# Contiguous rows for x and out, two DMA queues for the first loads, and another order of the first products

## The chip, the cores and the metric

The kernel runs on the eight NeuronCores of one Trainium2 chip. Core b computes batch b alone; nothing is exchanged between cores. The metric is the device time of the slowest core in microseconds. Before the change the median of three runs is 62.42 us (62.34 to 63.34).

## What is computed

Each core has one sequence x of 1024 rows and 128 columns, 32-bit floats, and one conditioning vector c. The reference, cut to what matters:

```python
mod = (silu(c) @ wmod)                 # six rows of 128: sa, ca, ga, sb, cb, gb
ga, gb = sign * max(abs, 0.25)         # the two gates, kept away from zero
h = layernorm(x) * (1 + ca) + sa
x = x + ga * causal_attention(h)       # q, k, v with biases, scale 1/sqrt(128)
h = layernorm(x) * (1 + cb) + sb
y = square(relu(h @ W_fc.T)) @ W_proj.T
x = x + gb * spikes(y) / 5             # five steps of a leaky integrator, count of spikes
```

## The kernel before

The 1024 rows are eight tiles of 128, and tile t holds rows 128t to 128t+127. In the on-chip buffer x_in a partition p holds row p of every tile. Tiles go in pairs: a chunk is two tiles, so there are chunks 0 to 3. Each chunk of x is one load (load_x, L274), and each finished part of the output is one store (L279). There are six parts: tiles 0, 1, 4 and 5 alone, tiles 2 and 3 together, and tiles 6 and 7 together. In memory x and out are [1024, 128], so a partition's share of a chunk is two separate runs of 512 bytes.

All engines follow orders written out by hand, and the order on one engine is strict: an instruction that waits holds up all behind it. TensorE starts with 21 products on constants (warm_up, L353). Its products then write to a ring of four banks called work. WORK_ORDER (L120) gives each product a number and by that a bank, and a product waits until the product four places ahead of it has been read (work_bank, L343). The first products are:

- M (q_weight, L377): the product of Wq and Wk. ScalarE scales it and splits it in two (scale_m, L588 and L590).
- MODA (modulation_a, L357, four instructions): the scale and shift columns for the first layer norm, read by VectorE (L754, L755).
- MODB (modulation_b, L357, eight instructions): scale and shift for the second layer norm and the two gates. VectorE reads them (L760 to L769) and then builds two diagonal matrices of the gates (gate_diagonals, L776 and L778).
- T1 c (t1, L411): the transposes of chunk c of the normalised x, called z1. ScalarE scales them into the keys (key_high_part, L617 and L620).
- QBIAS (L385, L386): the bias column of the queries. It needs the scaled M (m_step) and MODA.
- VALUE (value_weight, L393): Wv times the diagonal of the first gate. It needs diag_ga of L778. Behind it come the queries, the values, the scores and the rest.

VectorE computes the layer norm sums of a chunk (statistics1, L788 to L795) as soon as the chunk has landed. GpSimd makes the reciprocal deviation (L992) and, for chunk 0, a shift (L998). ScalarE then makes z1 of chunk 0 (L627), VectorE that of the other chunks (normalise1, L804). VectorE's order at the start is: sums of chunk 0, the rest of silu, sums of chunk 1, MODA, sums of chunk 2, z1 of chunk 1, MODB, the low part of M (m_low_part, L782), the gate diagonals, z1 of chunk 2, sums of chunk 3.

The loads are issued on two queues. SP's queue carries x of chunk 0, the columns (c and two biases, 12 bytes per partition), the first two of the six modulation weights (128 KB), x of chunk 1, the other four modulation weights (256 KB), x of chunks 2 and 3, Wv, W_fc and W_proj. ScalarE's own queue carries Wq and Wk in one load (128 KB), which it issues ahead of its first computation.

The kernel is built by build, called from kernel, which also lays out the inputs on the host.

Of the kernel before, what the change touches and what calls it, by code (L numbers as in the profile page):

```python
# [5 lines left out]
F32 = mybir.dt.float32  # L6
# [40 lines left out]
def build(nc, x, columns, w_mod, w_qk, wv, w_fc_t, w_proj_t, out):  # L47
# [13 lines left out]

    T, D = x.shape
    P = 128
    assert D == P and T % 512 == 0
    NT = T // P
    F = w_fc_t.shape[1]
    NF = F // P
    BANK = 512  # L70
# [12 lines left out]
    QK_SCALE = float(D) ** -0.5  # L83
    thetas = spike_thresholds()
    SHIFTA, SCALEA, GATEA, SHIFTB, SCALEB, GATEB = range(6)

    x_v = x.rearrange("(t p) d -> p t d", p=P)
    out_v = out.rearrange("(t p) d -> p t d", p=P)

    def tiles(c):  # L90
        first, n = CHUNKS[c]
# [9 lines left out]
    def rows(c):  # L101
        first, n = CHUNKS[c]
        return slice(first, first + n)
# [5 lines left out]
    def part_rows(o):  # L109
        first, n = PARTS[o]  # L110
        return slice(first, first + n)
# [6 lines left out]


    WORK_ORDER = [  # L120
# [16 lines left out]
    with ctx:  # L137
# [133 lines left out]
        @block.sync  # L271
        def _(sp):
            def load_x(c):
                sp.dma_start(x_in[:, rows(c), :], x_v[:, rows(c), :]).then_inc(x_loaded[c], 16)  # L274

            def store(o):

                sp.wait_ge(output_step[o], counted(o) + 2)
                sp.dma_start(out_v[:, part_rows(o), :], y_out[:, part_rows(o), :]).then_inc(stored, 16)  # L279

            load_x(0)
            sp.dma_start(columns_sb[:, :], columns).then_inc(columns_loaded, 16)
            sp.dma_start(wmod_sb[:, 0:2 * D], w_mod[:, 0:2 * D]).then_inc(mod_a_loaded, 16)
            load_x(1)
            sp.dma_start(wmod_sb[:, 2 * D:], w_mod[:, 2 * D:]).then_inc(mod_b_loaded, 16)
            for c in range(2, NC):
                load_x(c)
            sp.dma_start(wv_sb[:, :], wv).then_inc(v_loaded, 16)
            sp.dma_start(wfc_sb[:, :], w_fc_t).then_inc(fc_loaded, 16)
            sp.dma_start(wproj_sb[:, :, :], w_proj_t).then_inc(proj_loaded, 16)  # L290
            store(1)
            store(4)
            store(0)
            store(3)
            store(2)
            store(5)

            sp.wait_ge(stored, 16 * NO)

        @block.tensor  # L300
        def _(pe):
# [48 lines left out]
            def warm_up(n):  # L350

                for _ in range(n):
                    mm(scores[:, BLOCKS - 1, 0:2 * P], warm[:, 0:P], warm[:, :], start=True, stop=True)  # L353
# [6 lines left out]
            def modulation_a():  # L360

                dst = work_bank(("MODA",))
                pe.wait_ge(silu_step, 4)
                pe.wait_ge(mod_a_loaded, 16)
                columns_of(dst, (SCALEA, SHIFTA))
# [7 lines left out]
            def q_weight():  # L373

                dst = work_bank(("M",))
                pe.wait_ge(qk_loaded, 16)
                mm(dst[:, 0:D], wq_sb, wk_sb, start=True, stop=True).then_inc(work_ready, 1)  # L377

            def q_bias_column():

                dst = work_bank(("QBIAS",))
                pe.wait_ge(mod_step, 2)
                pe.wait_ge(m_step, 1)
                pe.wait_ge(qbias_step, 1)
                mm(dst[:, 0:1], m_sb[:, :], shift_ab[:, 0:1], start=True, stop=False)  # L385
                mm(dst[:, 0:1], wk_sb, bq_s[:, :], start=False, stop=True).then_inc(work_ready, 1)  # L386
# [18 lines left out]
            def t1(c):  # L405

                dst = work_bank(("T1", c))
                pe.wait_ge(const_step, 8)
                pe.wait_ge(z1_ready[c], len(tiles(c)))
                for i, t in enumerate(tiles(c)):  # L410
                    last = nc.tensor.transpose(dst[:, i * P:(i + 1) * P], z1[:, t, :], ident[:, :])  # L411
                last.then_inc(work_ready, 1)
# [86 lines left out]
                last.then_inc(work_ready, 1)  # L499

            warm_up(21)
            q_weight()
            modulation_a()
            modulation_b()
            t1(0)
            q_bias_column()
            t1(1)
            value_weight()
            query(0)
            t1(2)  # L510
# [57 lines left out]
        def _(act):  # L568
# [6 lines left out]
            def silu_exp():  # L575
                act.wait_ge(columns_loaded, 16)
                nc.scalar.activation(silu_den[:, :], c_sb, ACT.Exp, scale=-1.0).then_inc(silu_step, 1)
# [8 lines left out]
            def scale_m():  # L586
                src = ready(("M",))
                nc.scalar.activation(m_sb[:, :], src[:, 0:D], ACT.Copy, scale=QK_SCALE).then_inc(m_step, 1)  # L588
                act.wait_ge(m_step, 1)
                nc.scalar.activation(m_h[:, :], m_sb[:, :], ACT.Copy).then_inc(m_step, 1)  # L590

            def scale_bq():
                act.wait_ge(columns_loaded, 16)
                nc.scalar.activation(bq_s[:, :], bq_sb, ACT.Copy, scale=QK_SCALE).then_inc(qbias_step, 1)
# [19 lines left out]
            def key_high_part(c):  # L614
                src = ready(("T1", c))
                act.wait_ge(mod_step, 1)
                nc.scalar.activation(key_h[:, cols(c)], src[:, 0:width(c)], ACT.Copy, scale=scale_ab[:, 0:1])\  # L617
                    .then_inc(key_high[c], 1)
                if c in POOL_SPLIT:
                    nc.scalar.activation(key[:, cols(c)], src[:, 0:width(c)], ACT.Copy, scale=scale_ab[:, 0:1])\  # L620
                        .then_inc(key_joined[c], 1)
# [56 lines left out]
            def copy_current(o):  # L678
                src = ready(("DN", o))
                nc.scalar.activation(current[:, part_rows(o), :].rearrange("p t d -> p (t d)"),  # L680
                                     src[:, 0:PARTS[o][1] * P], ACT.Copy).then_inc(current_ready[o], 1)

            act.dma_start(wqk_sb[:, :, :], w_qk).then_inc(qk_loaded, 16)
            silu_exp()
            normalise1(0)
            scale_bq()
            scale_m()
            widen()
            key_high_part(0)
            copy_q_bias()  # L690
            split_wfc()
            key_high_part(1)
            copy_value()
            q_high_part(0)
            key_high_part(2)
# [40 lines left out]
        def _(dve):  # L736
# [43 lines left out]
            def m_low_part():  # L780
                dve.wait_ge(m_step, 2)
                v.tensor_tensor(m_l[:, :], m_sb[:, :], plain(m_h[:, :]), ALU.subtract).then_inc(m_step, 1)  # L782
# [18 lines left out]
            def normalise1(c):  # L801
                dve.wait_ge(rstd1_ready[c], 1)
                for t in tiles(c):
                    v.tensor_scalar(z1[:, t, :], x_in[:, t, :], mv1[:, t, 0:1], rstd1[:, t:t + 1],  # L804
                                    ALU.subtract, ALU.mult).then_inc(z1_ready[c], 1)
# [94 lines left out]
            modulation_a()  # L900
            statistics1(2)
            normalise1(1)
            modulation_b()
            m_low_part()
            gate_diagonals()
            normalise1(2)
            statistics1(3)
# [195 lines left out]
```

## Time and profile before

| what | before |
|---|---|
| median of three runs | 62.42 us (62.34 to 63.34) |
| profiled execution, span of the slowest core | 59.6 us (core 7) |
| profiled execution, spans of all cores | 57.3 to 59.6 us |
| TensorE busy | 49.7 us, 83% of the span |
| VectorE, ScalarE, GpSimd busy | 42.9, 30.1, 25.3 us |
| read from and written to memory | 1.64 MB and 0.52 MB |

The span goes from the first to the last instruction of a core. No time of its own is listed for the profiled execution besides the spans, so its span stands beside the median of the runs, which is 2.8 us longer. An engine is busy while it executes; an idle stretch is put down to what ended it. The chain of work that ended last is followed back from the last instruction: 46% of it is TensorE, 30% VectorE and 10% the load of x.

### The profile page before, as it was taken

The page shows a single profiled execution, that of the slowest core. Times are in us where ns is not written, and L with a number is a line of the kernel's source. Part 1 is how long each engine was busy: PE and PEld are TensorE (multiplying, and loading weights), DVE is VectorE, ACT ScalarE, POOL GpSimd, SP SyncE. Part 2 cuts the span into 40 slices and gives each one's busy share as a digit, 9 for nine tenths or more (in the row PEclk, how much of TensorE's full clock was granted, in tenths as well). Part 3 has the DMA queues.
Part 4 walks back from the last instruction along what each step waited for, and adds up shares of the span by engine and source line. Part 5 has one row for each costly group of instructions (what it writes and reads, how often), then busy time and mean ns, then how long its engine had stood idle before and what let it go on. Part 6 is the DMA issues. An engine that isn't in the chain of part 4 may idle for free.

```text
span 59.6 us, 1126 instructions; the slowest of 8 cores (57.3 to 59.6 us)
## 1 busy us (share of the span) xinstructions
PE 49.7 (83%) x355; PEld 45.6 (77%) x355; DVE 42.9 (72%) x143; ACT 30.1 (51%) x70; POOL 25.3 (42%) x48
## 2 busy tenths in 40 slices
PE   4999479659999999999999999999999999960000
PEld 3668379359999879889799898999999999940000
DVE  0026608997414896998899978566999999999940
ACT  2600741937558747846955786009879287000000
POOL 5506231754500720000299454802901248889900
PEclk9999999999999999999999999999999999999995
DMA  0579793000000000000000000000000000022022
GB/s 0 136 155 122 224 315 142 7 0 0 0 0 0 0 11 0 11 0 0 0 0 0 0 0 0 11 0 0 0 0 0 0 0 17 0 88 84 4 88 88
DMA packets 3222, 2.24 MB, mean 38 GB/s; under 512 B 400, under 2 KB 2832, under 8 KB 3216
## 3 DMA queue, kind: packets, MB, share of 16 engines
q1 hardware_dynamic: 3072, 2.03, 13.0%
q10 hardware_dynamic: 144, 0.13, 0.9%
q8 instruction: 3, 0.05, 0.3%
q14 instruction: 3, 0.02, 0.2%
HBM read 1.64 MB, written 0.52 MB: 36 GB/s over the span
## 4 chain that ended last, share of the span: by engine, by line
PE 46%; DVE 30%; DMA 10%; SPq 4%; issue 3%; ACT 3%
PE work L465 14%; DMA x_in<-x 10%; DVE spikes L871 8%; PE work L442 7%; DVE act L878 7%; PE work L452 4%; PE scores L306 4%; PE scores L308 4%; PE scores L307 4%; DVE spikes L867 3%; DVE more_spikes L871 3%; DVE more_spikes L867 2%; SPq L274 1%; DVE gated L893 1%; PE work L393 1%
## 5 line engine op out<-in xcount | busy, mean ns | idle before, releaser
L465 PE MATMUL work<-values,probs_t 128*128 128x128 f32 x72 | 9.0, 277 | 0.1
L465 PEld LDWEIGHTS work<-values,probs_t 128*128 128x128 f32 x72 | 8.4, 192 | 0.3 <-issue 0.3
L497 PE MATMUL work<-wproj_sb,act 128*128 128x128 f32 x64 | 7.8, 275 | 0.0
L1003 POOL TENSOR_TENSOR rstd<-var,minus_half 128x2 f32<-128x2 f32 x4 | 3.2, 808 | 10.1 <-DVE var L795 10.1
L497 PEld LDWEIGHTS work<-wproj_sb,act 128*128 128x128 f32 x64 | 7.5, 191 | 0.0
L639 ACT ACTIVATE probs<-scores,neg_max 128x128 f32<-128x128 f32 (+7 forms) x8 | 5.9, 742 | 2.9 <-DVE neg_max L814 2.9
L788 DVE BATCH_NORM_STATS2 stats<-x_in 128x6 f32<-128x128 f32 x8 | 1.9, 283 | 6.8 <-DMA x_in<-x 6.8
L814 DVE TENSOR_REDUCE neg_max<-scores 128x1 f32<-128x128 f32 (+7 forms) x8 | 5.9, 748 | 0.8 <-PE scores L436 0.8
L1015 POOL TENSOR_TENSOR h_l<-h,h_h 128x256 fp32r<-128x256 f32 x4 | 2.9, 730 | 5.9 <-ACT h L661 5.9
L353 PE MATMUL scores<-const-bfloat16-1.0 128*128 128x256 bf16 x21 | 4.6, 415 | 0.8 <-PEq L1096 0.8
L667 ACT ACTIVATE relu<-work 128x512 f32<-128x512 f32 x8 | 4.7, 597 | 1.1 <-PE work L308 0.8
L442 PE MATMUL work<-ident,probs 128*128 128x128 f32 x36 | 5.2, 275 | 0.0
L1009 POOL TENSOR_TENSOR key_l<-key,key_h 128x256 fp32r<-128x256 f32 x4 | 3.0, 746 | 4.9 <-ACT key L620 4.9
L849 DVE TENSOR_SCALAR z<-x,mv,rstd 128x128 f32<-128x128 f32 x8 | 4.3, 578 | 1.0 <-POOL rstd L1003 1.0
L306 PE MATMUL work<-h_h,wfc_h 128*128 128x256 f32 x16 | 4.8, 301 | 0.0
L306 PE MATMUL scores<-key_h,q_h 128*128 128x512 f32 (+2 forms) x12 | 4.7, 390 | 0.0
L992 POOL TENSOR_TENSOR rstd<-var,minus_half 128x2 f32<-128x2 f32 x4 | 2.8, 702 | 4.3 <-DVE var L795 4.3
L307 PE MATMUL work<-h_h,wfc_l 128*128 128x256 f32 x16 | 4.5, 279 | 0.0
L308 PE MATMUL work<-h_l,wfc_h 128*128 128x256 f32 x16 | 4.5, 279 | 0.0
L353 PEld LDWEIGHTS scores<-const-bfloat16-1.0 128*128 128x128 bf16 x21 | 2.9, 143 | 2.0 <-issue 0.7
L646 ACT ACTIVATE probs_t<-work 128x512 f32<-128x512 f32 (+2 forms) x7 | 3.4, 520 | 1.9 <-PE work L442 1.9
L878 DVE TENSOR_TENSOR act<-relu 128x512 f32<-128x512 f32 x6 | 4.1, 718 | 0.5 <-ACT relu L667 0.5
(115 smaller groups left out, 130.2 us busy)
## 6 DMA issues: line engine op xcount, KB each, us to landing
x_in<-x SPq DMA_DIRECT2D x4, 128.0 KB, 5.0
wmod_sb<-w_mod SPq DMA_DIRECT2D x1, 256.0 KB, 5.1
wfc_sb<-w_fc_t SPq DMA_DIRECT2D x1, 256.0 KB, 5.7
wproj_sb<-w_proj_t SPq DMA_DIRECT2D x1, 256.0 KB, 5.9
out<-y_out SPq DMA_DIRECT2D x4, 64.0 KB, 1.6
out<-y_out SPq DMA_DIRECT2D x2, 128.0 KB, 1.8
wqk_sb<-w_qk ACTq DMA_DIRECT2D x1, 128.0 KB, 3.2
wmod_sb<-w_mod SPq DMA_DIRECT2D x1, 128.0 KB, 3.5
```

Source lines behind the costliest of these rows:

```text
L306: mm(dst, a_h, b_h, start=start, stop=False)
L307: mm(dst, a_l, b_h, start=False, stop=False)
L308: return mm(dst, a_h, b_l, start=False, stop=stop)
L353: mm(scores[:, BLOCKS - 1, 0:2 * P], warm[:, 0:P], warm[:, :], start=True, stop=True)
L442: last = nc.tensor.transpose(dst[:, (kt % BLOCKS) * P:(kt % BLOCKS + 1) * P], probs[t][:, kt * P:(kt + 1) * P], ident[:, :])
L465: last = mm(dst[:, 0:D], probs_t[t][:, kt, :], values[:, kt, :], start=kt == 0, stop=kt == t)
L497: last = mm(dst[:, i * P:(i + 1) * P], act2[c][:, j, own], wproj_sb[:, j, :], start=j == 0, stop=j == NF - 1)
L639: nc.scalar.activation(probs[t][:, :], score_bank(t)[:, 0:(t + 1) * P], ACT.Exp, bias=neg_max[:, t:t + 1], accum_out=row_sum[:, t:t + 1])\
L667: nc.scalar.activation(relu[c][:, u * n:(u + 1) * n, :].rearrange("p j t -> p (j t)"), src[:, 0:n * width(c)], ACT.Relu).then_inc(relu_rea ...
L814: v.reduce_max(neg_max[:, t:t + 1], score_bank(t)[:, 0:(t + 1) * P], AX.X, negate=True)\
L871: v.scalar_tensor_tensor(count[:, own, :], src, thetas[n], count[:, own, :], ALU.is_gt, ALU.add).then_inc(output_step[o], 1)
L878: v.tensor_tensor(act2[c][:, own, :], relu[c][:, own, :], relu[c][:, own, :], ALU.mult)\
```

## The change

x arrives as [128, 8, 128] (partition, tile, column), transposed on the host, and out leaves in the same form; so a partition's share of a chunk of x is one run of 1024 bytes, and so is that of an output part of two tiles. An output part of one tile is still one run of 512 bytes per partition. SP's queue now carries the four chunks of x first and then Wv, W_fc and W_proj. ScalarE's queue carries the columns, the first two modulation weights, Wq and Wk, and the other four modulation weights. TensorE's order becomes MODA, T1 0, M, T1 1, QBIAS, MODB, VALUE, and the banks follow it. ScalarE makes the keys of chunk 0 ahead of scaling M, and those of chunk 1 ahead of copying the bias column. VectorE makes the low part of M ahead of reading MODB.

```diff
--- before.py
+++ after.py
@@ -61,10 +61,9 @@
 
 
 
-    T, D = x.shape
-    P = 128
-    assert D == P and T % 512 == 0
-    NT = T // P
+    P, NT, D = x.shape
+    assert D == P and NT % 4 == 0
+    T = NT * P
     F = w_fc_t.shape[1]
     NF = F // P
     BANK = 512
@@ -84,9 +83,6 @@
     thetas = spike_thresholds()
     SHIFTA, SCALEA, GATEA, SHIFTB, SCALEB, GATEB = range(6)
 
-    x_v = x.rearrange("(t p) d -> p t d", p=P)
-    out_v = out.rearrange("(t p) d -> p t d", p=P)
-
     def tiles(c):
         first, n = CHUNKS[c]
         return range(first, first + n)
@@ -118,7 +114,7 @@
 
 
     WORK_ORDER = [
-        ("M",), ("MODA",), ("MODB",), ("T1", 0), ("QBIAS",), ("T1", 1), ("VALUE",), ("Q", 0), ("T1", 2), ("V", 0),
+        ("MODA",), ("T1", 0), ("M",), ("T1", 1), ("QBIAS",), ("MODB",), ("VALUE",), ("Q", 0), ("T1", 2), ("V", 0),
         ("ROWS",), ("Q", 1), ("V", 2), ("T1", 3), ("Q", 2), ("V", 1), ("PT", 0, 0), ("V", 3), ("A", 0),
         ("PT", 2, 0), ("PT", 1, 0), ("Q", 3), ("PT", 3, 0), ("A", 1), ("PT", 4, 1), ("PT", 4, 0), ("PT", 5, 0),
         ("PT", 5, 1), ("A", 4), ("A", 5), ("PT", 6, 0), ("PT", 7, 1), ("PT", 7, 0), ("PT", 6, 1), ("T2", 0),
@@ -271,20 +267,17 @@
         @block.sync
         def _(sp):
             def load_x(c):
-                sp.dma_start(x_in[:, rows(c), :], x_v[:, rows(c), :]).then_inc(x_loaded[c], 16)
+                sp.dma_start(x_in[:, rows(c), :], x[:, rows(c), :]).then_inc(x_loaded[c], 16)
 
             def store(o):
 
                 sp.wait_ge(output_step[o], counted(o) + 2)
-                sp.dma_start(out_v[:, part_rows(o), :], y_out[:, part_rows(o), :]).then_inc(stored, 16)
+                sp.dma_start(out[:, part_rows(o), :], y_out[:, part_rows(o), :]).then_inc(stored, 16)
 
             load_x(0)
-            sp.dma_start(columns_sb[:, :], columns).then_inc(columns_loaded, 16)
-            sp.dma_start(wmod_sb[:, 0:2 * D], w_mod[:, 0:2 * D]).then_inc(mod_a_loaded, 16)
             load_x(1)
-            sp.dma_start(wmod_sb[:, 2 * D:], w_mod[:, 2 * D:]).then_inc(mod_b_loaded, 16)
-            for c in range(2, NC):
-                load_x(c)
+            load_x(2)
+            load_x(3)
             sp.dma_start(wv_sb[:, :], wv).then_inc(v_loaded, 16)
             sp.dma_start(wfc_sb[:, :], w_fc_t).then_inc(fc_loaded, 16)
             sp.dma_start(wproj_sb[:, :, :], w_proj_t).then_inc(proj_loaded, 16)
@@ -499,12 +492,12 @@
                 last.then_inc(work_ready, 1)
 
             warm_up(21)
+            modulation_a()
+            t1(0)
             q_weight()
-            modulation_a()
+            t1(1)
+            q_bias_column()
             modulation_b()
-            t1(0)
-            q_bias_column()
-            t1(1)
             value_weight()
             query(0)
             t1(2)
@@ -680,16 +673,19 @@
                 nc.scalar.activation(current[:, part_rows(o), :].rearrange("p t d -> p (t d)"),
                                      src[:, 0:PARTS[o][1] * P], ACT.Copy).then_inc(current_ready[o], 1)
 
+            act.dma_start(columns_sb[:, :], columns).then_inc(columns_loaded, 16)
+            act.dma_start(wmod_sb[:, 0:2 * D], w_mod[:, 0:2 * D]).then_inc(mod_a_loaded, 16)
             act.dma_start(wqk_sb[:, :, :], w_qk).then_inc(qk_loaded, 16)
+            act.dma_start(wmod_sb[:, 2 * D:], w_mod[:, 2 * D:]).then_inc(mod_b_loaded, 16)
             silu_exp()
             normalise1(0)
             scale_bq()
+            key_high_part(0)
             scale_m()
             widen()
-            key_high_part(0)
+            key_high_part(1)
             copy_q_bias()
             split_wfc()
-            key_high_part(1)
             copy_value()
             q_high_part(0)
             key_high_part(2)
@@ -900,8 +896,8 @@
             modulation_a()
             statistics1(2)
             normalise1(1)
+            m_low_part()
             modulation_b()
-            m_low_part()
             gate_diagonals()
             normalise1(2)
             statistics1(3)
@@ -1092,11 +1088,11 @@
     in_maps = []
     for b in range(CORES):
         columns = np.stack([get("L0_c")[b], get("L0_attn_bq"), get("L0_attn_bv")], axis=1)
-        in_maps.append({k: np.ascontiguousarray(a) for k, a in {"x": x[b], "columns": columns, **shared}.items()})
+        in_maps.append({k: np.ascontiguousarray(a) for k, a in {"x": x[b].reshape(x.shape[1] // 128, 128, d).transpose(1, 0, 2), "columns": columns, **shared}.items()})
     nc = _bacc.Bacc("TRN2", target_bir_lowering=False, num_devices=CORES)
     args = [nc.dram_tensor(k, in_maps[0][k].shape, mybir.dt.from_np(in_maps[0][k].dtype), kind="ExternalInput").ap()
             for k in ("x", "columns", "w_mod", "w_qk", "wv", "w_fc_t", "w_proj_t")]
-    args.append(nc.dram_tensor("out", x.shape[1:], F32, kind="ExternalOutput").ap())
+    args.append(nc.dram_tensor("out", in_maps[0]["x"].shape, F32, kind="ExternalOutput").ap())
     build(nc, *args)
     results = _run(nc, in_maps, core_ids=list(range(CORES))).results
-    return np.stack([r["out"] for r in results])
+    return np.stack([r["out"].transpose(1, 0, 2).reshape(x.shape[1:]) for r in results])
```

## Rows read from the trace of the kernel before

**Rows 1.** Span and mean granted clock of the slowest core.

```profile
core 7: 59.6 us, clock 0.986
```

**Rows 2.** The chain that ended last, core 7: start us, us, what.

```profile
3.20 5.96 DMA x_in<-x
...
12.61 0.76 PE work L393 x2
13.37 0.21 PE work L306
...
17.25 0.12 PE scores L307
```

**Rows 3.** Timeline of VectorE, core 7: start us, us, line, operation, out<-in [idle before].

```profile
4.14 0.49 DVE L788 BATCH_NORM_STATS2 stats<-x_in 128x6 f32<-128x128 f32 x2 [4.14 <-DMA x_in<-x]
...
10.00 0.60 DVE L804 TENSOR_SCALAR z<-x_in,mv,rstd 128x128 f32<-128x128 f32 x2
10.51 0.15 DVE L760 TENSOR_SCALAR scale_ab<-work 128x1 f32<-128x1 f32 x1
...
11.15 0.16 DVE L769 SCALAR_TENSOR_TENSOR gate_ab<-gate_sign,gate_size 128x2 f32<-128x2 f32 x1
...
12.19 0.27 DVE L778 TENSOR_SCALAR diag_ga<-ident,gate_ab 128x128 f32<-128x128 f32 x1
```

**Rows 4.** Timeline of TensorE, core 7, before VALUE.

```profile
5.20 0.63 PE L377 MATMUL work<-wqk_sb 128*128 128x128 f32 x2
5.62 0.94 PE L357 MATMUL work<-silu,wmod_sb 128*128 128x1 f32 x4
7.78 1.87 PE L357 MATMUL work<-silu,wmod_sb 128*128 128x1 f32 x8 [1.23 <-DMA wmod_sb<-w_mod]
9.51 0.67 PE L411 MATMUL work<-ident,z 128*128 128x128 f32 x2
9.97 0.43 PE L385 MATMUL work<-shift_ab,m_sb 128*128 128x1 f32 x2
...
10.74 0.66 PE L411 MATMUL work<-ident,z 128*128 128x128 f32 x2
```

**Rows 5.** DMA issues: KB each and us from issue to landing.

```profile
out<-y_out SPq DMA_DIRECT2D x2, 128.0 KB, 1.8
wqk_sb<-w_qk ACTq DMA_DIRECT2D x1, 128.0 KB, 3.2
```

**Rows 6.** Windows of core 7: length, busy by engine, PEclk, DMA share, GB/s.

```profile
2.50:3.00 0.50, 0.50 (x4) 0.37 (x3) 0.00 (x0) 0.00 (x0) 0.00 (x0) 1.00 0.98 305
...
8.50:9.00 0.50, 0.50 (x4) 0.50 (x3) 0.00 (x0) 0.00 (x0) 0.00 (x0) 1.00 0.96 343
```

**Rows 7.** Timeline of ScalarE, core 7.

```profile
1.18 1.28 ACT L577 ACT_TABLE_LOAD   x1 [1.18 <-PEq L1096]
...
6.28 0.88 ACT L627 ACTIVATE z<-x_in,shift,rstd 128x128 f32<-128x128 f32 x2 [1.74 <-POOL shift L998]
...
7.16 0.25 ACT L588 ACTIVATE m_sb<-work 128x128 f32<-128x128 f32 x1
...
10.22 0.47 ACT L617 ACTIVATE key_h<-work,scale_ab 128x256 fp32r<-128x256 f32 x1 [2.07 <-PE work L411]
```

**Rows 8.** Timeline of VectorE, core 2: the landings of chunks 0 and 2.

```profile
3.57 0.49 DVE L788 BATCH_NORM_STATS2 stats<-x_in 128x6 f32<-128x128 f32 x2 [3.57 <-DMA x_in<-x]
...
7.66 0.49 DVE L788 BATCH_NORM_STATS2 stats<-x_in 128x6 f32<-128x128 f32 x2 [0.62 <-DMA x_in<-x]
```

**Rows 9.** Timeline of TensorE, core 2: VALUE.

```profile
10.69 0.77 PE L393 MATMUL work<-diag_ga,wv_sb 128*128 128x128 f32 x2
```

**Rows 10.** Timeline of TensorE, core 3: MODB at the full clock.

```profile
7.53 1.05 PE L357 MATMUL work<-silu,wmod_sb 128*128 128x1 f32 x8 [0.56 <-DMA wmod_sb<-w_mod]
```

**Rows 11.** One window of core 0, the same columns.

```profile
12.00:17.00 5.00, 4.94 (x23) 4.88 (x24) 2.50 (x10) 3.02 (x8) 2.17 (x3) 0.50 0.00 0
```

**Rows 12.** The same window of core 2.

```profile
12.00:17.00 5.00, 5.00 (x40) 4.91 (x38) 2.57 (x8) 3.68 (x11) 2.11 (x3) 0.83 0.00 0
```


## The prediction

> **What bounds the kernel now.** I read the spans of the cores first, then the chain that ended last, then the timelines of the first 17 us. The slowest core takes 59.6 us [rows 1]. In its chain [rows 2] the reader is to see two stretches. From 12.61 us, where VALUE starts, the first part of the chain is TensorE product after TensorE product. Everything in that part and behind it is the same work in the same order after the change. Ahead of it the chain is a load: chunk 2 of x, from its issue at 3.20 to its landing at 9.16. TensorE's own work ahead of VALUE (M, MODA, MODB, two transposes, QBIAS [rows 4]) has long gaps. So the start of VALUE, which I call V, carries the end of the kernel with it, and the question is where V goes. It is 12.61 on core 7.
>
> Why chunk 2 counts today: VectorE must do the sums of chunk 2 (from 9.16) and z1 of chunk 1 before it reads MODB at 10.51 [rows 3], although MODB's last product ended at 9.65 [rows 4]. Then come the reading of MODB, the low part of M and the gate diagonals, of which diag_ga ends at 12.46 and releases VALUE. So V = landing of chunk 2 + 3.45. On core 2 chunk 2 lands at 7.66 [rows 8] and V is 10.69 [rows 9], 3.03 later, which fits.
>
> **The change part by part.**
>
> *The new order makes one long chain.* T1 0 moves ahead of MODB, and MODB behind QBIAS, which waits for the scaled M, which ScalarE now makes behind the keys of chunk 0. Counted from the landing of chunk 0:
>
> - to the end of z1 of chunk 0: sums start at 4.14 [rows 3] and z1 ends at 6.28 + 0.88 = 7.16 [rows 7], so 3.02 us;
> - T1 0 to the first key instruction: 10.22 - 9.51 = 0.71 [rows 4, 7];
> - two key instructions of 0.47 that overlap a little, taken as 0.75, and m_sb, 0.25 [rows 7]: 1.00;
> - QBIAS: 10.74 - 9.97 = 0.77 [rows 4];
> - MODB, eight instructions: 1.87 [rows 4];
> - VectorE from MODB's end to the end of gate_ab: 11.15 + 0.16 - 10.51 = 0.80; the two diagonals of 0.27, taken as 0.50 with overlap; release of VALUE 12.61 - 12.46 = 0.15 [rows 2, 3]: 1.45.
>
> The sum is 3.02 + 0.71 + 1.00 + 0.77 + 1.87 + 1.45 = 8.82. M itself (0.63) lies beside ScalarE's key work and costs nothing. If that cover were gone, it would add at most 0.63. The low part of M moves ahead of MODB's reading, where VectorE is idle for MODB's 1.87 us. What waits behind the new waits on TensorE is all of VALUE and later, and that is counted, since V is counted.
>
> *When chunk 0 lands.* Today 4.14 [rows 3]. It is 256 runs of 512 bytes, beside the load of Wq and Wk. After the change it is 128 runs of 1024 bytes, beside the tiny columns. The nearest row is the load of Wq and Wk, which has exactly the new shape and lands 3.2 us after its issue at the same moment [rows 5], at about 3.9. It shares the engines with a full load, where the new one shares them with 1.5 KB and the start of the next ones. The bounds are 3.0 (0.57 under core 2's 3.57 of rows 8, as much as the better sharing could give) and 4.14 (no gain). I take 3.5.
>
> How much of that is the longer runs? With the 512-byte runs of x in the window, the engines moved 305 GB/s at a busy share of 0.98; with runs of 2048 bytes alone 343 GB/s at 0.96 [rows 6]. That is 311 against 357 at full share, so the runs of x gain under 15% of about 0.5 us. The Trainium skill, "DMA: Bandwidth & Descriptors", section Specifications, has 512 bytes as the least transfer for line rate, which speaks against any gain from this part. By that rule the longer runs are worth nothing, and the trace nearly agrees. What may move chunk 0 is its company.
>
> So V = 3.5 + 8.82 = 12.3, against 12.61: 0.3 us earlier on core 7.
>
> *Chunk 2 is now third on its queue.* It is still needed: T1 1 stands ahead of QBIAS and needs z1 of chunk 1, which VectorE makes behind the sums of chunk 2. From landing to the end of that z1 it is 10.60 - 9.16 = 1.44 [rows 2, 3], and then T1 1 takes about 0.46 (9.97 - 9.51, [rows 4]). So V is also at least the landing of chunk 2 + 1.44 + 0.46 + 0.77 + 1.87 + 1.45 = + 5.99. This binds if chunk 2 lands after 6.3. Today some 900 KB are issued up to and with chunk 2, and it lands at 9.16. After the change 384 KB of x precede its end on its own queue, and if the other queue moves as many runs beside it, some 640 KB in all. Taking the transfers to begin at about 2.0 (an estimate: landing of the first load at 3.9 less its transfer and its tail), 7.2 us times 640/900 gives 7.1, the late bound. The early bound is the x alone, 2.0 + 7.2 x 384/900 = 5.1. I take 6.2, since x no longer queues behind the modulation weights, whose second load lands only at 7.78 [rows 4]. Then it just doesn't bind.
>
> *ScalarE issues four loads instead of one.* Its table load of 1.28 us starts after the issue, at 1.18 [rows 7]. Three more issues of some 0.45 us put its end at 3.8, and the exponential of the columns at about 3.9. Silu is finished on VectorE behind the sums of chunk 0, which end no earlier than 4.2. Cost on the path: nothing; if chunk 0 landed at 3.0, up to 0.2. MODA then starts when the warm-up ends, at 5.20 [rows 4], in place of M.
>
> *Stores.* The last store, 128 KB, takes 1.8 us [rows 5] and is at the end of the path. It halves its number of runs. By the ratio of rows 6 I take 0.1 off; the bounds are 0 and 0.2.
>
> *TensorE's clock.* V is not all. Behind V the same kind of product advances by 0.21 us at 13.37 and by 0.12 at 17.25 [rows 2], the two levels of 1.2 and 2.4 GHz. Every us in the low level loses 0.43 us. When the clock rises differs by core: in the window from 12 to 17 us core 0 has a granted clock of 0.50, core 2 one of 0.83 [rows 11, 12]. After the change TensorE idles some 1.4 us just ahead of VALUE, as today (1.2 us), and its work on core 2 and the like no longer runs on from T1 1 into VALUE. I put 0.1 us on this for the slowest core, between -0.5 (work is denser before, the clock holds) and +0.6.
>
> Sum for the slowest core: -0.3 - 0.1 + 0.1 = -0.3, that is a span of 59.3. The part around the span, 62.42 - 59.6 = 2.8, stays. This gives 62.1; I say 62.2, because cores like core 2, with V at 10.69 now and about 3.0 + 8.82 = 11.8 then, get slower and give the maximum over eight cores more candidates. A difference of under 2% (1.25 us) is about what a measurement of this kernel can't tell from no change.
>
> **The rivals.**
>
> 1. *Chunk 2 lands late (slower).* Two queues share the same engines, so the modulation weights, Wq and Wk run beside x and take half the rate. At 7.1 the second chain gives V = 13.1, +0.5, so 62.9 less the store, 62.8; at 7.6 it is 63.3; from 7.9 on, the kernel is more than 2% slower, and at 9.16 it would be 65. For it: the late bound above. Against: core 2 has it at 7.66 already with more ahead of it [rows 8]. The Trainium skill, same page, section "Issuing engines are not separate DMA queues", says that loads of all issuing engines run on the same 16 engines and interleave; that is this rival's ground, and no row of before shows two long loads side by side. Chance 0.20, half of it beyond 2%.
>
> 2. *The high clock holds through MODB (faster).* On core 3 MODB takes 1.05 instead of 1.87 [rows 10]. With TensorE busier between 5 and 9 us that could be so on all slow cores. MODB gives back 0.82, T1 0 and QBIAS about 0.45, so V = 11.0: 60.8. Against: TensorE still idles about half of the time between 6 and 9 us. Chance 0.17.
>
> 3. *Chunk 0 lands where it did.* By the rule on 512 bytes, and if the company of the load doesn't matter, it stays at 4.14. Then V = 12.96: 62.7. Chance 0.15.
>
> My forecast, 62.2 with its own range of 61.7 to 62.6, has 0.48.
>
> **How the numbers follow.** Faster by over 2% (under 61.2) is rival 2: 0.17. Slower by over 2% (over 63.7) is half of rival 1: 0.10. The rest is 0.73. The range starts at rival 2's time, 60.8, which leaves some 0.06 below it, and ends at 63.4, which takes rival 3 and the nearer half of rival 1 and leaves out about 0.12.
>
> **What would show each step.** In the profile after: chunk 0 lands near 3.5, and VectorE's first sums start there; the third sums start before 6.3; TensorE starts T1 0 near 6.5, QBIAS near 8.3, MODB near 9.0, and idles until VALUE near 12.3. VectorE reads MODB right at its end, and diag_ga releases VALUE. What would make it wrong: MODB of 1.05 us on the slowest core (rival 2), T1 1 waiting for z1 of chunk 1 (rival 1), MODB waiting for its weights, or a granted clock that rises much later or earlier than about 17 us.

## The result: 3% slower, and outside the range

The kernel after takes 64.31 us (median of four runs, 63.54 to 64.58), the kernel before 62.38 us. The ratio is 1.032, with an interval of 1.025 to 1.038. I had forecast 62.2 with a range of 60.8 to 63.4, and gave 0.10 to "slower by over 2%".

The ratio of this section and all below is taken from undisturbed runs alone, so it need not equal the quotient of the medians. The profiled execution of after took 64.58 us.

**The profile after.** First the spans and the granted clock by core:

```profile
core 0: 59.5 us, clock 0.985
core 1: 62.7 us, clock 0.859
...
core 4: 61.5 us, clock 0.900
```

The slowest core has 62.7 us where it had 59.6 [rows 1], 3.1 more, while the medians are only 1.9 apart. The two profiled executions are not alike: the time of after's is 1.9 us above its longest span (64.58 against 62.7), and in every other run below the two are 1.8 to 1.9 apart. So the profiled execution of before took about 61.5 us (an estimate, 59.6 + 1.9), some 0.9 less than its median. What the two profiles differ by is more than the change costs as a rule.

The records of the clock are not complete either. Core 0 here and core 7 before [rows 1] have 0.985 and 0.986, yet MODB takes 1.84 and 1.87 us on them [rows 4], as on the cores whose windows show 0.50, and 1.05 at the full clock [rows 10]. On these two cores the level is read from the times of the products; why the records differ stays open.

The slowest core's chain that ended last, in order of time (start us, us, what):

```profile
1.63 7.54 DMA x_in<-x
9.20 0.48 DVE stats L784 x2
10.10 0.52 DVE z L800 x2
10.76 0.66 PE work L404 x2
11.63 0.43 PE work L379 x2
12.06 1.72 PE work L350 x8
15.36 0.77 PE work L386 x2
```

The reader is to see the same load of chunk 2 as before [rows 2], landing at 9.17 although it was issued 1.6 us earlier. And behind it stands a longer chain than before: the sums, z1 of chunk 1, T1 1 (L404), QBIAS (L379), MODB (L350), and only then VALUE (L386), at 15.36 where it was 12.61. That is 2.75 of the 3.1 us. The other 0.35 us lies behind VALUE, where the rest of the span is 47.34 instead of 46.99. By the steps of its products the clock rose near 21.1 us, 5.7 behind VALUE, where it had risen near 17.1, 4.5 behind it. TensorE's timeline on this core shows who waited for what:

```profile
5.88 0.58 PE L350 MATMUL work<-silu,wmod_sb 128*128 128x1 f32 x4 [1.07 <-DMA wmod_sb<-w_mod]
6.96 0.41 PE L404 MATMUL work<-ident,z 128*128 128x128 f32 x2 [0.50 <-ACT z L620]
9.41 0.80 PE L370 MATMUL work<-wqk_sb 128*128 128x128 f32 x2 [2.04 <-DMA wqk_sb<-w_qk]
10.76 0.66 PE L404 MATMUL work<-ident,z 128*128 128x128 f32 x2 [0.55 <-DVE z L800]
11.21 0.42 PE L378 MATMUL work<-shift_ab,m_sb 128*128 128x1 f32 x2
...
11.92 1.84 PE L350 MATMUL work<-silu,wmod_sb 128*128 128x1 f32 x8
15.36 0.77 PE L386 MATMUL work<-diag_ga,wv_sb 128*128 128x128 f32 x2 [1.59 <-DVE diag_ga L774]
```

Against [rows 4], M (L370) moved from 5.20 to 9.41, since Wq and Wk landed only then. MODB moved from 7.78 to 11.92. T1 0 is earlier by 2.5 us, and nothing came of it. M did not decide on this core either: T1 1 stood 0.55 us idle behind it, for the z1 of chunk 1 that VectorE makes behind the sums of chunk 2.

Core 4 is the second slowest, and there it is another load. VectorE and TensorE on core 4:

```profile
8.04 0.84 PE L350 MATMUL work<-silu,wmod_sb 128*128 128x1 f32 x4 [2.87 <-DMA wmod_sb<-w_mod]
```

```profile
8.92 0.16 DVE L750 TENSOR_SCALAR scale_ab<-work 128x1 f32<-128x1 f32 x1 [0.93 <-PE work L350]
9.06 0.47 DVE L784 BATCH_NORM_STATS2 stats<-x_in 128x6 f32<-128x128 f32 x2
```

MODA waited 2.87 us for its weights. VectorE must read MODA ahead of the sums of chunk 2, so these start at 9.06 without waiting for the load of chunk 2 at all, and VALUE is at 15.21. Over the eight cores VALUE starts at 12.87, 15.36, 14.64, 13.14, 15.21, 13.41, 14.23 and 12.96.

The issues on core 1 tell the same of the loads (KB each, us from issue to landing):

```profile
wmod_sb<-w_mod ACTq DMA_DIRECT2D x1, 256.0 KB, 8.1
...
wmod_sb<-w_mod ACTq DMA_DIRECT2D x1, 128.0 KB, 4.6
wqk_sb<-w_qk ACTq DMA_DIRECT2D x1, 128.0 KB, 7.7
```

Wq and Wk take 7.7 us instead of 3.2 [rows 5]. The rates of the page over the first slices of the span, first before (slices of 1.49 us), then after (1.57 us), show that two queues moved no more than one at first:

```profile
GB/s 0 136 155 122 224 315 142 7 0 0 0 0 0 0 11 0 11 0 0 0 0 0 0 0 0 11 0 0 0 0 0 0 0 17 0 88 84 4 88 88
```

```profile
GB/s 0 147 109 142 317 281 46 5 0 0 0 0 0 0 10 0 0 10 0 0 0 0 0 0 10 0 0 0 0 0 0 0 0 10 5 80 45 42 81 86
```

Up to 6.0 us before had moved (136 + 155 + 122) x 1.49 = 615 KB. After had moved (147 + 109 + 142) x 1.57 = 625 KB up to 6.3 us. As a mean over the eight cores it is 110 GB/s before and 108 after up to 6.0 us, and 162 and 172 up to 9.0 us.

### The profile page after: what moved, and what is told of

It reads as the page before. It is cut to its first block, busy times and chain, and to the rows that moved or that the text cites. A ratio compares the mean times of both kernels' runs of the same rounds, so it can differ in the third digit from the quotient of the medians.

```text
span 62.7 us, 1127 instructions; the slowest of 8 cores (59.5 to 62.7 us)
## 1 busy us (share of the span) xinstructions
PE 49.7 (79%) x355; PEld 45.5 (73%) x355; DVE 42.8 (68%) x143; ACT 30.3 (48%) x70; POOL 25.2 (40%) x48
## 4 chain that ended last, share of the span: by engine, by line
PE 49%; DVE 29%; DMA 12%; ACT 2%; issue 2%; SPq 1%; DVEq 0%
PE work L458 13%; DMA x_in<-x 12%; DVE spikes L867 8%; PE work L435 7%; DVE act L874 6%; PE work L445 4%; PE scores L299 4%; PE scores L301 4%; PE scores L300 4%; PE work L350 3%; DVE spikes L863 3%; DVE more_spikes L867 3%; PE work L404 2%; DVE more_spikes L863 1%; DVE gated L889 1%
## 5 line engine op out<-in xcount | busy, mean ns | idle before, releaser
L346 PE MATMUL scores<-const-bfloat16-1.0 128*128 128x256 bf16 x21 | 4.1, 377 | 0.8 <-PEq L1092 0.8
L301 PE MATMUL scores<-key_l,q_h 128*128 128x512 f32 (+2 forms) x12 | 4.3, 358 | 0.0
```

Source lines behind the costliest of these rows:

```text
L301: return mm(dst, a_h, b_l, start=False, stop=stop)
```

## The experiments

Each part of the change can be made alone. I call them L (the rows of x and out), Q (the two queues) and O (the orders on TensorE, ScalarE and VectorE). Four kernels came first, with two theories: theory Q, that the late landings are the loss, and theory O, that the new order is. The edits are those of the change's diff, taken alone. They are shown in short: a list of loads or products stands for the lines that issue them in that order, and the banks of WORK_ORDER always follow TensorE's order. Each time stands beside one of the kernel before that was measured with it, so the latter varies from 61.52 to 62.18.

**L alone** (layout_alone).

```diff
-        x_v = x.rearrange("(t p) d -> p t d", p=P)
+        x_v = x            # [128, 8, 128], out alike; queues and orders as before
```

> The kernel before with the contiguous rows of x and out alone; queues and orders as before. Theory Q (the split of the loads over two queues lands Wq/Wk, the modulation weights and chunk 2 late, and the new order waits for exactly these): this part is innocent, chunk 2 lands up to 0.5 us earlier than 9.2 and VALUE moves with it: 62.38 becomes 61.9 to 62.4. Theory L (the layout is the cause): 64 or more. Theory O (the new order alone costs it): the same as Q here, 61.9 to 62.4.

Measured: 62.15 us against 62.18, ratio 0.995 (0.984 to 1.006). Innocent, and worth nothing that can be measured. The Trainium skill's 512 bytes for line rate ("DMA: Bandwidth & Descriptors", Specifications) agrees with it.

**Q alone** (queues_alone).

```diff
-            sp: x0, columns, modulation a, x1, modulation b, x2, x3 ...
-            act: Wq/Wk
+            sp: x0, x1, x2, x3 ...
+            act: columns, modulation a, Wq/Wk, modulation b
```

> The kernel before with the loads split over two queues as after; layout of x and all orders as before. Theory Q: Wq/Wk and the four modulation weights land near 9 to 10 us on the slow cores, M stands first on TensorE, so MODA and all behind it wait: VALUE near 14 to 15 instead of 12.6, 64 to 65.5. Theory O: the split costs nothing by itself, 62.0 to 62.6.

Measured: 62.83 us, ratio 1.015 (1.003 to 1.027). It lies between the two ranges: the direction of theory Q, but about a third of its size.

**O alone** (order_alone).

```diff
-            M, MODA, MODB, T1 0, QBIAS, T1 1, VALUE
+            MODA, T1 0, M, T1 1, QBIAS, MODB, VALUE   # and ScalarE's, VectorE's order as after
```

> The kernel before with the new orders on TensorE, ScalarE and VectorE alone; layout and queues as before. Chunk 2 still lands at 7.7 to 9.2, and QBIAS and MODB now stand behind T1 1, which needs it: VALUE = landing of chunk 2 + 6 to 6.6, near 15.5 on the slow cores. Theory O (the order is what costs): 65 to 65.5. Theory Q (the queues are what costs): the order would cost no more than 1 us, 62.4 to 63.4.

Measured: 65.07 us, ratio 1.051 (1.042 to 1.060), slower than the whole change. Its slowest core, 5, shows the mechanism most plainly. TensorE there:

```profile
7.49 0.64 PE L377 MATMUL work<-wqk_sb 128*128 128x128 f32 x2
11.46 0.66 PE L411 MATMUL work<-ident,z 128*128 128x128 f32 x2 [3.33 <-DVE z L804]
11.91 0.43 PE L385 MATMUL work<-shift_ab,m_sb 128*128 128x1 f32 x2
...
12.62 1.84 PE L357 MATMUL work<-silu,wmod_sb 128*128 128x1 f32 x8
16.06 0.76 PE L393 MATMUL work<-diag_ga,wv_sb 128*128 128x128 f32 x2 [1.59 <-DVE diag_ga L778]
```

TensorE stands 3.33 us in front of T1 1 (L411), which needs z1 of chunk 1, which VectorE makes behind the sums of chunk 2. Those start at 9.90. QBIAS and MODB stand behind it. VALUE is 6.16 us behind the sums' start (16.06 - 9.90). The same sum holds on the other cores: 9.20 and 15.36 on core 1, 8.45 and 14.61 on core 2. In the kernel before it was 12.61 - 9.18 = 3.43.

**L and Q** (layout_and_queues), the kernel after with the orders of before.

```diff
-            MODA, T1 0, M, T1 1, QBIAS, MODB, VALUE
+            M, MODA, MODB, T1 0, QBIAS, T1 1, VALUE   # and ScalarE's, VectorE's order
```

> The kernel after with the orders put back to those of before. Theory O: the loss is gone, 61.8 to 62.4. Theory Q: the loss stays, since M stands first on TensorE and waits for Wq/Wk behind the modulation weights: 63.5 to 65.

Measured: 62.7 us, ratio 1.012 (1.006 to 1.017). Neither range was hit. Most of the loss is gone with the order, and about 1% stays with the queues. On its slowest core M waits 3.90 us for Wq/Wk and all behind M waits with it:

```profile
8.51 0.80 PE L370 MATMUL work<-wqk_sb 128*128 128x128 f32 x2 [3.90 <-DMA wqk_sb<-w_qk]
9.10 2.56 PE L350 MATMUL work<-silu,wmod_sb 128*128 128x1 f32 x12
...
13.25 0.77 PE L386 MATMUL work<-diag_ga,wv_sb 128*128 128x128 f32 x2
```

**L and O** (layout_and_order), run later, completes the table.

```diff
-            sp: x0, x1, x2, x3 ...    act: columns, modulation a, Wq/Wk, modulation b
+            sp: x0, columns, modulation a, x1, modulation b, x2, x3 ...    act: Wq/Wk
```

> The kernel after with the queues of before (columns, modulation weights and x all on SP's queue, Wq/Wk on ScalarE's). VALUE = landing of chunk 2 + 6.16, and chunk 2 landed at 7.7 to 9.5 with this layout and these queues: VALUE 14.4 to 15.6, 64.6 to 65.3, as order_alone. If the two queues are what costs, 62 to 63.

Measured: 64.43 us against 61.52, ratio 1.048 (1.040 to 1.057). That is just below the first range, and VALUE, at 13.62 to 15.18, begins below its own.

| kernel | orders of before | orders of after |
|---|---|---|
| layout and queues of before | 1 | 1.051 |
| layout alone | 0.995 | 1.048 |
| queues alone | 1.015 | not run |
| layout and queues | 1.012 | 1.032 |

So the order costs about 5% with the old queues and about 2% with the new ones (1.032 / 1.012). The queues cost about 1.2% with the old order, and with the new order they give back some of its loss (1.048 to 1.032). Why they do is not shown. The sums of chunk 2 start at 7.7 us as a mean over the cores of after and at 8.3 in layout_and_order, but on the slowest core at 9.20 and 9.02, and the two profiled executions took 64.58 and 64.42 us.

**Which wait of the new order?** T1 1 moved behind MODB (t1_1_late). Theory C is that chunk 2 is the loss, through T1 1. Theory S is that it is the chain from chunk 0 or MODA through M and QBIAS.

```diff
-            t1(1)
             q_bias_column()
             modulation_b()
+            t1(1)             # and ScalarE's keys of chunk 1 behind the bias column and W_fc
```

> The kernel after with T1 1 moved behind MODB (and the keys of chunk 1 behind the bias column and W_fc on ScalarE); layout and queues as after. Theory C (VALUE is late because QBIAS and MODB stand behind T1 1, which needs chunk 2: VALUE = landing of chunk 2 + 6.16): that term falls to landing + about 3.2, and the chain from chunk 0 (+ 9.4, less the 0.46 of T1 1) or Wq/Wk is left: VALUE 12.5 to 13.5, 62.4 to 63.3. Theory S (the serial chain from chunk 0 over the keys, M, QBIAS and MODB is what costs): 64 to 64.5, as after.

Measured: 64.16 us, ratio 1.035 (1.027 to 1.043). Nothing came back, which is theory S's number. The profile is that of the fastest of its five executions, 63.42 us; the others took 64.11 to 64.35. Its slowest core, 5, TensorE:

```profile
7.92 0.58 PE L350 MATMUL work<-silu,wmod_sb 128*128 128x1 f32 x4 [2.52 <-DMA wmod_sb<-w_mod]
8.36 0.41 PE L404 MATMUL work<-ident,z 128*128 128x128 f32 x2
8.71 0.49 PE L370 MATMUL work<-wqk_sb 128*128 128x128 f32 x2
9.91 0.56 PE L378 MATMUL work<-shift_ab,m_sb 128*128 128x1 f32 x2 [0.71 <-issue]
...
10.76 1.84 PE L350 MATMUL work<-silu,wmod_sb 128*128 128x1 f32 x8
...
14.19 0.77 PE L386 MATMUL work<-diag_ga,wv_sb 128*128 128x128 f32 x2 [1.06 <-DVE diag_ga L774]
```

T1 1 no longer holds up anything, and VALUE is 1.17 us earlier than on the slowest core of after. But it is still 6.27 us behind MODA, and MODA waited 2.52 us for its weights. So two chains end at MODB, one from chunk 2 and one from the loads of ScalarE's queue through MODA, M and QBIAS, and taking one away leaves the other. That the second is as long as the first in the four slower executions is inferred from their times; no trace shows it.

**MODB ahead of both** (modb_ahead): the order of after, with MODB ahead of T1 1 and QBIAS.

```diff
             q_weight()
+            modulation_b()
             t1(1)
             q_bias_column()
-            modulation_b()
```

> The kernel after with MODB ahead of T1 1 and QBIAS, behind T1 0 and M; the rest as after. Theory C and theory S both free MODB from what stood ahead of it; it then waits for its own weights, which landed at 8 to 10.2: VALUE = that + 3.4, 11.9 to 13.6, so 62.2 to 63.4. If the loss stays at 64 or more, neither wait is the cause and the split queues are, through the weights of MODB.

Measured: 62.6 us against 61.95, ratio 1.007 (1.001 to 1.012). So the place of MODB, behind QBIAS and T1 1, is what the new order costs. T1 0 ahead of MODB is harmless: with both queues the orders of before gave 1.012. Where the loads are late VALUE still is, at 13.88 on the slowest core, 0, where M waits:

```profile
9.53 0.80 PE L370 MATMUL work<-wqk_sb 128*128 128x128 f32 x2 [2.38 <-DMA wqk_sb<-w_qk]
10.42 1.87 PE L350 MATMUL work<-silu,wmod_sb 128*128 128x1 f32 x8
```

**Wq/Wk first on ScalarE's queue** (wqk_first), the kernel after otherwise.

```diff
+            act.dma_start(wqk_sb[:, :, :], w_qk)
             act.dma_start(columns_sb[:, :], columns)
             act.dma_start(wmod_sb[:, 0:2 * D], w_mod[:, 0:2 * D])
-            act.dma_start(wqk_sb[:, :, :], w_qk)
```

> The kernel after with Wq/Wk first on ScalarE's queue. Theory M (M waits for Wq/Wk, which landed at 6.3 to 9.3, and QBIAS for M): M runs near 7, and 0.5 to 1 us comes back: 63.3 to 63.8. Theory C: M lies beside the wait for chunk 2, which doesn't land earlier; nothing comes back: 64 to 64.6. MODA's weights and the columns land up to 1 us later in either.

Measured: 64.88 us (64.43 to 65.48) against 61.95, above both ranges; even the fastest execution is 4% above the kernel before, so nothing came back. On core 0 Wq/Wk landed 2.9 us after their issue, and the first modulation weights, now behind them, 7.8 us after theirs. MODA became the late one there:

```profile
9.54 0.98 PE L350 MATMUL work<-silu,wmod_sb 128*128 128x1 f32 x4 [4.91 <-DMA wmod_sb<-w_mod]
```

Over the eight cores Wq/Wk take 4.7 to 7.7 us in third place (after) and 2.8 to 4.9 in first place (here), and the first modulation weights 3.4 to 6.7 in second place and 4.4 to 7.8 in third. So a later place costs more, but the second was late too on some cores. The Trainium skill, "DMA: Bandwidth & Descriptors", section "Issuing engines are not separate DMA queues", says that loads issued by several engines run on the same 16 DMA engines, and that issuing them so saves only the time of issuing. The traces agree up to 6 us, by the 625 KB against 615 KB above; up to 9 us after moved 6% more.

**The clock.** In the kernel before the granted clock falls to the low level between 7 and 10 us, depending on the core, and rises again 3 to 6 us behind VALUE. The next kernels put products on constants into TensorE's gaps (warm_up(n) issues n of them). They change no output. The first (layout_warm) starts from L alone.

```diff
             q_weight()
+            warm_up(3)
             modulation_a()
+            warm_up(10)
             modulation_b()
             t1(0)
             q_bias_column()
+            warm_up(10)
             t1(1)
+            warm_up(14)
             value_weight()
```

> The kernel before with the new layout and 37 more products on constants on TensorE in its gaps: 3 ahead of MODA, 10 ahead of MODB, 10 ahead of T1 1, 14 ahead of VALUE; they leave the result as it is. If the granted clock fell to 0.50 between 7 and 10 us because TensorE idled, it now stays at 1.00: MODB takes 1.05 instead of 1.87, and the 4 to 5 us at the low level behind VALUE give back 0.43 each: 60.0 to 61.0. Rival: the clock falls all the same, the products take 0.21 each and VALUE goes to 13.5: 63 or more.

Measured: median 61.68 us against 61.95, between the two ranges, but spread from 59.49 to 64.53: inconclusive as a time. The profile shows both theories at once. On six cores the clock stayed high, and there the spans are 56.9 to 58.0. On cores 0 and 4 it fell near 10.5 us, VALUE stood behind 14 products at the low level until 15.06 and 15.11, and the spans are 59.9 and 59.8. On both, MODB's weights landed at 9.0, so TensorE stood idle ahead of MODB, for 0.72 and 0.80 us; on the other six it was 0.30 at most.

**More ahead of MODB, fewer ahead of VALUE** (warm_more_modb).

```diff
-            3, 10, 10, 14
+            3, 18, 8, 6
```

> As layout_warm, with 18 instead of 10 products on constants ahead of MODB, 8 instead of 10 ahead of T1 1 and 6 instead of 14 ahead of VALUE. In layout_warm the clock fell on the two cores where the weights of MODB landed at 9.0, and VALUE waited for 14 products at the low level there. If the gap ahead of MODB is what lets the clock fall, it now holds on nearly all cores and VALUE starts at landing of chunk 2 + 3.5: 60.0 to 61.0. Rival (it falls elsewhere): 61.5 to 62.5, with VALUE past 13 on some core.

Measured: 59.57 us against 61.52, ratio 0.962 (0.954 to 0.970), below the range expected. This beats both kernels. It has the new layout too, which alone gave 0.995. TensorE on its slowest core, 6:

```profile
6.46 2.18 PE L351 MATMUL scores<-const-bfloat16-1.0 128*128 128x256 bf16 x18
8.47 0.95 PE L355 MATMUL work<-silu,wmod_sb 128*128 128x1 f32 x8
...
11.98 0.46 PE L391 MATMUL work<-diag_ga,wv_sb 128*128 128x128 f32 x2
12.20 0.37 PE L304 MATMUL work<-key_h,m_h 128*128 128x256 f32 x1
```

MODB takes 0.95 instead of 1.87 [rows 4], and the products behind VALUE run at the high level from the start. Windows of this core (length, busy by engine, PEclk, DMA share, GB/s):

```profile
5.00:10.00 5.00, 5.00 (x44) 4.57 (x43) 2.33 (x15) 2.21 (x8) 1.61 (x4) 1.00 0.77 226
10.00:15.00 5.00, 4.86 (x43) 4.36 (x41) 4.57 (x21) 4.44 (x13) 3.37 (x5) 1.00 0.00 1
```

Against [rows 11, 12], where the window from 12 to 17 had 0.50 and 0.83, the granted clock is 1.00. From VALUE to the start of the last down products it is now 34.6 us (11.98 to 46.60) instead of 36.7 (12.61 to 49.30): 2.1 us. The remaining 0.6 is VALUE's own start. The Trainium skill, "TensorE: Matmul & The Clock Gate", section "What's actually happening", says that the low clock is the default and activity releases it; by that rule busy gaps keep it high, and the trace agrees.

**None ahead of VALUE** (warm_none_value).

```diff
-            3, 18, 8, 6
+            3, 18, 8, 0
```

> As warm_more_modb with none ahead of VALUE, so VALUE can't be late for them. If the wait ahead of VALUE (1.2 to 1.6 us) is long enough to let the clock fall again, it falls near 13 and the time is 61.0 to 62.0; if what counts is only that TensorE is busy until T1 1, the time is that of warm_more_modb or 0.2 lower.

Measured: 59.69 us, ratio 0.965 (0.959 to 0.972), the same within the intervals. The last six products are not what counts. On core 5 of its profile the weights of MODB landed at 9.0 behind 0.98 us of idle time, the clock fell near 11.5, and the span was 60.2 where the seven others had 55.9 to 57.2.

**The kernel after with its gaps filled** (after_warm).

```diff
+            warm_up(6)
             modulation_a()
+            warm_up(4)
             t1(0)
+            warm_up(8)
             q_weight()
+            warm_up(4)
             t1(1)
             q_bias_column()
             modulation_b()
+            warm_up(10)
             value_weight()
```

> The kernel after with 32 more products on constants on TensorE: 6 ahead of MODA, 4 ahead of T1 0, 8 ahead of M, 4 ahead of T1 1, 10 ahead of VALUE. If the low clock is part of the loss, QBIAS and MODB take 0.3 and 1.05 instead of 0.84 and 1.84 and the stretch behind VALUE isn't slowed: 61.5 to 62.8. If the loss is the waiting alone, 63.8 to 65.

Measured: median 62.32 us (59.86 to 62.63) against 61.52 of before, in the first range. In the profile six of eight cores hold the high clock all through and have spans of 56.5 to 57.8. Their mean is 57.3, which is 0.7 above the mean core of warm_more_modb (56.6), where in the first two profiles the mean core of after is 2.4 above that of before (60.9 against 58.5). So at the high clock the longer chain costs less. How much less is not shown, since the six are also the cores where no load was very late. And the products help the kernel before at least as much: 62.32 is 2.75 us above the 59.57 of warm_more_modb. The late loads stay: on core 0, M starts only at 8.97 behind 1.29 us of idle time, the clock falls, MODB takes 1.84 and the span is 60.8.

## Why the prediction was wrong, point by point

- *What bounds the kernel.* Right: VALUE's start carried the end. Between the two profiles it moved by 2.75 us on the slowest core; the median moved by 1.9.
- *The part around the span, 2.8 us.* Mis-sized: it is 1.9 in the profile after and 1.8 to 1.9 in all later runs. The 2.8 set the span of one short execution against the median of others.
- *Landing of chunk 2 + 3.45, and core 2 fits.* The rule holds where VALUE waits for diag_ga (3.29 to 3.43 on cores 1, 3, 5, 6 and 7 of before). Core 2 was no test of it: its VALUE [rows 9] has no wait and stands right behind T1 1.
- *The long chain from chunk 0, 8.82 us.* The mechanism is right and its size was short. On core 0, where nothing else is late, chunk 0 lands at 3.47 and VALUE starts at 12.87: 9.40. The 0.58 is in the hand-overs: 0.14 ahead of T1 0, 0.25 ahead of QBIAS, 0.07 in QBIAS and 0.15 from MODB's end to VALUE, less 0.03 in MODB.
- *Chunk 0 lands at 3.5.* Nearly right: its sums start at 3.42 to 3.91, as a mean 0.2 earlier than before. The estimate of the longer runs was not sound, as neither window of [rows 6] holds one length alone: in the second, 52 of 126 packets are under 2 KB. That the runs are worth little is shown by L alone.
- *Chunk 2 lands at 6.2 and just doesn't bind.* This is the step that failed. The sums of chunk 2 waited for the load until 9.20 on core 1 and 8.07 on core 6, past my late bound of 7.1. My term behind it, 5.99, measured 6.16. Putting in 9.20 gives 15.36. I had scaled the landing by the bytes issued up to chunk 2, 900 KB in 7.2 us, and let x escape the modulation weights. The rates above speak against such a scale. By their slices about 1450 of the 1640 KB had moved when chunk 2 landed on core 7 of before, so most of what stood behind it had moved too. On core 1 of after it landed with about 1500 KB moved, but on core 7 of after at 6.35 us with about 860 (136 GB/s up to there).
- *MODA starts when the warm-up ends, at 5.20.* Wrong too. I counted ScalarE's four issues and found them hidden, which they are, but never priced the landing of MODA's weights on the new queue. They came late enough for MODA to start at 8.04 on core 4 and 7.33 on core 2.
- *M costs nothing, at most 0.63.* Wrong in its bound: I gave M its duration and not the landing of its load, and M waited until 9.41 on core 1. There it stayed hidden behind chunk 2; in layout_and_queues and modb_ahead it did not.
- *The cores like core 2 get slower.* Right, but by more than 1.1 us: its VALUE went from 10.69 [rows 9] to 14.64.
- *The stores, 0.1 us.* Not told apart; within the interval of L alone.
- *The clock, +0.1.* Between the two slowest cores it was 0.35 behind VALUE. Its larger share, QBIAS and MODB at the low level, was in the chain's sum already.
- *Rival 1, chunk 2 late,* is what happened on the slowest core, with 0.20 where it deserved the most. Its price was close: it gave 65 us for a landing at 9.16, and the execution with 9.17 took 64.58. Its statement that no row of before shows two long loads side by side was wrong: Wq and Wk ran beside chunk 0 there, as the step on chunk 0 says itself. *Rival 3* (chunk 0 as before) did not occur as a mean, and it did not decide on the slowest core. *Rival 2* did not occur by itself. Made to occur on the orders and queues of before, it was worth nearly 4%.

The order, which I took for about neutral, is the main cause, and this is shown: 1.051 alone, and back to 1.007 with MODB moved forward. That the queues cost about 1% with the old order is shown too. I did not expect the order to matter because I took chunk 2, which it waits for, to be early; with the queues of before, where chunk 2 is not early, it costs most. Why the loads land so unevenly over the cores (chunk 2's sums at 6.2 to 9.2) stays open: no run separates the sharing of the engines within a core from what the other cores do.

## What to carry to other kernels

When a product moves behind others on an engine with a strict order, list every load that these others wait for and give each its latest landing, not its usual one. The maximum over eight cores takes the worst. A second queue moved hardly more in the first 9 us here, and a load's place on its queue changed its landing by about 3 us (Wq and Wk, the medians of 8 cores), so the order of the loads has to follow the order of need over both queues together. And look at the granted clock ahead of the dense stretch: filling TensorE's gaps with idle products gave 3.8%, where no reordering tried here gained anything.

## What the runs showed of the hardware

The load of Wq and Wk, 128 KB, took 2.8 to 4.9 us from issue to landing over the eight cores when it stood first on its queue (wqk_first), and 4.7 to 7.7 us when it stood third (after), beside a queue of x in both. The same load of x, third on its queue, was taken up at 6.2 to 9.2 us by the eight cores of one execution.

In the three kernels with added products and the orders of before, the profiles show 24 cores. On the three where TensorE stood idle for 0.72 to 0.98 us ahead of MODB the clock fell behind it; on the other 21, with 0.30 us at most there, it stayed at 1.00. In after_warm such a gap did not decide: core 6 had 1.03 us ahead of MODA and held the clock, and core 1 lost it near 12 us behind a gap of 0.45. On core 5 of warm_none_value, one of the three, the granted clock was 0.65 from 10 to 15 us, where core 6 of warm_more_modb had 1.00 (above):

```profile
10.00:15.00 5.00, 4.23 (x27) 3.76 (x27) 4.09 (x22) 3.30 (x9) 2.88 (x4) 0.65 0.01 4
```
